# Routed experts one attention iteration later, and other engines for the sums with expert rows

**Profile.** The page is one execution under the profiler, slowest core; times in us unless marked ns, Lnnn a source line. Parts: engine busy times, 40 slices in busy tenths (PEclk is TensorE's granted clock), DMA queues, the critical chain, the costliest instruction groups (busy, mean ns, idle before and its releaser), DMA issues.

```text
span 204.4 us, 7088 instructions
## 1 busy us (share of the span) xinstructions
PE 190.6 (93%) x2329; PEld 152.0 (74%) x2329; DVE 137.7 (67%) x490; ACT 132.9 (65%) x319; POOL 92.4 (45%) x127
## 2 busy tenths in 40 slices
PE   6899999999999999994999999999999999999933
PEld 6476676665666666662799999999999999666612
DVE  5889996778978777774244555555555454678993
ACT  3288878798767777775265566566556556577630
POOL 4748730000477777772015445445545545522500
PEclk9999999999999999999699999999999999999996
DMA  4720499500964911112667778778887611177045
GB/s 128 237 94 14 135 227 205 81 5 0 282 202 132 284 62 62 58 55 59 176 166 184 181 194 222 201 208 218 206 215 209 200 42 42 39 235 260 0 138 198
DMA packets 28242, 29.92 MB, mean 146 GB/s; under 512 B 4000, under 2 KB 20928, under 8 KB 28208
## 3 DMA queue, kind: packets, MB, share of 16 engines
q1 hardware_dynamic: 25936, 24.79, 47.1%
q0 software_dynamic: 2272, 4.69, 6.6%
HBM read 20.02 MB, written 9.45 MB: 144 GB/s over the span
## 4 chain that ended last, share of the span: by engine, by line
PE 62%; POOL 15%; DVE 8%; issue 8%; ACT 3%; DMA 2%; POOLq 0%; DVEq 0%; ACTq 0%
PE feat L727 18%; POOL sorted_x L457 15%; PE o_bank L741 9%; PE feat L741 8%; PE kv_bank L613 3%; PE feat L596 3%; PE feat L578 3%; PE feat L508 3%; PE feat L509 3%; PE feat L525 2%; PE o_bank L641 1%; PE o_bank L519 1%; PE feat L519 1%; DVE pk_tok L1108 1%; PE feat L715 1%
## 5 line engine op out<-in xcount | busy, mean ns | idle before, releaser
L895 ACT ACTIVATE q_all<-feat,b_T 128x128 f32<-128x128 f32 x156 | 44.5, 369 | 31.0 <-PE feat L727 31.0
L483 POOL DMA_INDIRECT token_y<-k_all,slots_all x39 | 37.3, 957 | 46.2 <-DVE k_all L1202 45.5
L457 POOL DMA_INDIRECT sorted_x<-rows_all,place_i x32 | 30.9, 965 | 35.1 <-issue 35.1
L727 PE MATMUL feat<-v_all,w_slot 128*128 128x128 f32 x312 | 42.3, 279 | 0.3 <-issue 0.3
L727 PEld LDWEIGHTS feat<-v_all,w_slot 128*128 128x128 f32 x312 | 38.8, 195 | 1.0 <-issue 1.0
L741 PE MATMUL o_bank<-w_sb,q_all 128*128 x160 | 21.2, 275 | 0.0
L1194 DVE SCALAR_TENSOR_TENSOR gated_b<-b_all,slots_all,out_row 128x128 f32<-128x128 f32 x39 | 13.8, 354 | 10.7 <-issue 10.7
L741 PE MATMUL feat<-w_sb,q_all 128*128 x152 | 20.1, 275 | 0.0
L835 ACT ACTIVATE k_feat<-feat 128x512 f32<-128x512 f32 x16 | 9.5, 596 | 16.1 <-PE feat L578 16.1
L741 PEld LDWEIGHTS o_bank<-w_sb,q_all 128*128 128x128 f32 x160 | 19.4, 192 | 0.0
L578 PE MATMUL feat<-rw_bd,k_all 32*128 32x256 f32 x256 | 18.3, 400 | 0.2 <-ACT q_feat L848 0.2
(11 more groups left out here) (152 smaller groups left out, 312.8 us busy)
## 6 DMA issues: line engine op xcount, KB each, us to landing
w_slot<-in_w SPq DMA_DIRECT2D x39, 256.0 KB, 3.2
sorted_x<-ones_f SPq DMA_DIRECT2D x4, 650.0 KB, 11.7
x_all<-in_x SPq DMA_DIRECT2D x7, 256.0 KB, 4.3
slots_all<-sorted_x SPq DMA_DIRECT2D x23, 65.0 KB, 3.1
out<-x_all SPq DMA_DIRECT2D x5, 256.0 KB, 2.5
w_sb<-token_y SPq DMA_DIRECT2D x3, 256.0 KB, 3.1
w_sb<-token_y SPq DMA_DIRECT2D x1, 768.0 KB, 7.1
out<-x_all SPq DMA_DIRECT2D x6, 128.0 KB, 2.1
```

What stands on the lines that cost most here:

```text
L457: pool.indirect_dma_start(sorted_x, bass.IndirectOffsetOnAxis(ap=place_i[:, t:t + 1], axis=0), rows_all[:, t, :], None).then_inc(x_moved, 16)
L483: pool.indirect_dma_start(token_y, bass.IndirectOffsetOnAxis(ap=slot_rows[j % SLOT_RING][:, D + 1:XW].bitcast(I32), axis=0), y_sb[j % Y_RI ...
L727: ins = pe.matmul(bank[:, a * P:(a + 1) * P], w1_slot[j % W1_RING][:, a * P:(a + 1) * P], xsT[j % X_RING][:, :], start=True, stop=True)
L895: act.activation(hidden_T[j % H_RING][:, a * P:(a + 1) * P], hid_bank[j % HID][:, a * P:(a + 1) * P], ACT.Gelu, bias=b1_T[:, bass.ds(e * I ...
```

**Old kernel.**

| | us |
|---|---|
| median of 3 runs | 207.31 (205.75 to 207.41) |
| the profiled execution: its time | 206.17 |
| its span in the trace | 204.4 |
| PE busy in the span | 190.6 (93%) |
| DVE busy | 137.7 (67%) |
| ACT busy | 132.9 (65%) |
| POOL busy | 92.4 (45%) |

**Computes.**

```python
xn = layernorm(x)                                     # x: (16, 256, 128)
q, k, v = heads(xn @ Wq + bq), heads(xn @ Wk + bk), heads(xn @ Wv + bv)
qp, kp = relu(q @ rw) + EPS, relu(k @ rw) + EPS       # per head, 8 -> 64
kv = einsum('bhsf,bhsd->bhfd', kp, v)
attn = einsum('bhsf,bhfd->bhsd', qp, kv) / (einsum('bhsf,bhf->bhs', qp, kp.sum(2)) + EPS)
probs = softmax(xn @ wr + br); e = top1(probs); gate = p1 / (p1 + p2)
ffn = gate * (gelu(xn @ w1[e] + b1[e]) @ w2[e] + b2[e])   # w1: 128x512, w2: 512x128
out = x + attn @ Wo + bo + ffn
```

**Modification.** Three things are changed. `SPLIT` is 14 instead of 13, so that attention iteration 13 runs ahead of the experts, with the PSUM banks of the experts renamed to suit. All eight sums of a pair of batches with its expert rows are made by GpSimd, in the order 5, 6, 7, 0, 1, 2, 3, 4, and `token_y` is loaded in four transfers. For batches 13, 14 and 15, TensorE first multiplies the finished row sum by the identity into the PSUM bank of the projection (`rows_to_bank`), the projection accumulates on it, and ScalarE copies the bank to `x_all`; the three `residual` calls of VectorE are gone.

```diff
@@ -42,7 +42,7 @@
 FILLS = -(-SLOTS // PADS)
 PARTS = [(0, 2), (2, 8), (8, AHEAD)]
 FIRST_MOVES = 4
-SPLIT = 13
+SPLIT = 14
 KF_MOVES = {i: 2 for i in range(FIRST_MOVES + 1, SPLIT)}
 QF_MOVES = {i: 2 for i in range(FIRST_MOVES, SPLIT - 1)}
 W2_AT = 5
@@ -59,8 +59,9 @@
 ONES = [0, 6, 12, NBATCH]
 MASK_STEPS = 6
 EARLY = 4
-YT_LOADS = [(10, 12), (0, 2), (12, 16), (8, 10), (2, 8)]
-POOL_PAIRS = [0, 1, 2, 3]
+YT_LOADS = [(10, 12), (12, 16), (0, 4), (4, 10)]
+PAIRS = [5, 6, 7, 0, 1, 2, 3, 4]
+ON_ACT = NBATCH - 3
 LN_EPS = 1e-5
 EPS = 1e-6
 
@@ -191,10 +192,12 @@
         kv_bank = kv_ps_t[:, 0:2 * (P + 1)].rearrange("p (a n) -> p a n", a=2)
         o_bank, wo_bank = o_ps_t[:, :], o_ps_t[:, 0:K * D]
         kt_bank, tail_wo_bank = feat[1][:, 0:512], feat[1][:, 512:512 + K * D]
-        last_bank, last_wo_bank = feat[0][:, 0:512], feat[1][:, 0:K * D]
-        hid_bank = [feat[2][:, 0:I], feat[0][:, 0:I], feat[0][:, I:2 * I]]
-        xsT_bank = [feat[2][:, I:I + P], kv_ps_t[:, 0:P]]
-        y_bank = [o_ps_t[:, 0:D], feat[1][:, 0:D]]
+        last_bank = feat[0][:, 0:512]
+        last_wo_bank = [feat[2][:, 0:K * D], feat[2][:, 512:512 + K * D]]
+        keyed, queried, queried_too = feat[(SPLIT + 1) % 3], feat[(SPLIT + 2) % 3], feat[SPLIT % 3]
+        hid_bank = [keyed[:, 0:I], queried[:, 0:I], queried[:, I:2 * I]]
+        xsT_bank = [keyed[:, I:I + P], kv_ps_t[:, 0:P]]
+        y_bank = [o_ps_t[:, 0:D], queried_too[:, 0:D]]
 
         zeroed = sem("zeroed")
         ones_made = sem("ones_made")
@@ -228,7 +231,7 @@
         pk_turned, inv_ready, tok_scaled, tok_ready = sem("pk_turned"), sem("inv_ready"), sem("tok_scaled"), sem("tok_ready")
         r_ready, out_stored = sem("r_ready"), sem("out_stored")
         yt_in = [sem(f"yt_in{n}") for n in range(len(YT_LOADS))]
-        y_added, pool_added = sem("y_added"), sem("pool_added")
+        y_added, r_act = sem("y_added"), sem("r_act")
         slot_in = [sem(f"slot_in{u}") for u in range(SLOT_RING)]
         x_part_in = [sem(f"x_part_in{n}") for n in range(len(PARTS))]
         w1_in = [sem(f"w1_in{u}") for u in range(W1_RING)]
@@ -261,7 +264,7 @@
 
         def projected_bank(b):
 
-            return wo_bank if b < TILED else {12: kv_ps_t[:, 0:K * D], NBATCH - 1: last_wo_bank}.get(b, tail_wo_bank)
+            return wo_bank if b < TILED else {12: kv_ps_t[:, 0:K * D], 14: last_wo_bank[0], 15: last_wo_bank[1]}.get(b, tail_wo_bank)
 
         def v_rows(at):
             return strided(v_all[:, at, 0:1], [(VS, K), (2 * DK, H + 1), (1, DK)])
@@ -362,7 +365,8 @@
                 sp.dma_start(out_b[lo:hi].rearrange("b p n -> p b n"), x_all[:, lo:hi, :]).then_inc(out_stored, 16)
 
             def store_summed(b):
-                sp.wait_ge(r_ready, b + 1)
+                sp.wait_ge(r_ready, min(b + 1, ON_ACT))
+                due(sp, r_act, b + 1 - ON_ACT)
                 store(b, b + 1)
 
             sp.wait_ge(placed, 3)
@@ -379,22 +383,16 @@
                 sp.wait_ge(y_out[j % Y_RING], 16 * (j // Y_RING + 1))
             for n, (lo, hi) in enumerate(YT_LOADS):
                 sp.dma_start(y_tok[:, lo:hi, :], token_y_b[lo:hi].rearrange("b p n -> p b n")).then_inc(yt_in[n], 16)
-            store_summed(10)
-            sp.wait_ge(pool_added, 1)
-            store(0, 2)
-            store_summed(11)
-            sp.wait_ge(pool_added, 2)
-            store(2, 4)
-            store_summed(12)
-            sp.wait_ge(y_added, 4)
-            store(8, 10)
-            sp.wait_ge(pool_added, 3)
-            store(4, 6)
-            store_summed(13)
-            sp.wait_ge(pool_added, 4)
-            store(6, 8)
-            store_summed(14)
-            store_summed(15)
+            sp.wait_ge(y_added, 1)
+            store(10, 11)
+            for n in PAIRS[3:]:
+                sp.wait_ge(y_added, PAIRS.index(n) + 1)
+                store(2 * n, 2 * n + 2)
+                if n == PAIRS[5]:
+                    store_summed(11)
+                    store_summed(12)
+            for b in range(ON_ACT, NBATCH):
+                store_summed(b)
             sp.wait_ge(out_stored, 16 * stores[0])
 
         @block.gpsimd
@@ -485,11 +483,11 @@
 
             for j in range(SLOTS):
                 put(j)
-            for n in POOL_PAIRS:
-                pool.wait_ge(r_ready, 2 * n + 2)
+            for n in PAIRS:
+                pool.wait_ge(r_ready, SPLIT - 3)
                 yt_loaded(pool, 2 * n)
                 pool.tensor_tensor(x_all[:, 2 * n:2 * n + 2, :], x_all[:, 2 * n:2 * n + 2, :], y_tok[:, 2 * n:2 * n + 2, :],
-                                   ALU.add).then_inc(pool_added, 1)
+                                   ALU.add).then_inc(y_added, 1)
 
         @block.tensor
         def _(pe):
@@ -654,12 +652,16 @@
                                             attn_T[b % 2][:, k * P + GD * j:k * P + GD * (j + 1)], wo_sb[:, :],
                                             start=True, stop=True)
                 else:
-                    if b in (13, 14):
-                        pe.wait_ge(r_ready, 12 if b == 13 else 14)
                     for k in range(K):
                         ins = pe.matmul(bank[:, k * D:(k + 1) * D], attn_T[b % 2][:, k * P:(k + 1) * P], wo_sb[:, :],
-                                        start=True, stop=True)
+                                        start=b < ON_ACT, stop=True, skip_group_check=b >= ON_ACT)
                 ins.then_inc(wo_ps, 1)
+
+            def rows_to_bank(b):
+                if b == ON_ACT:
+                    pe.wait_ge(r_ready, ON_ACT - 1)
+                pe.wait_ge(y_added, PAIRS.index(b // 2) + 1)
+                pe.matmul(projected_bank(b), ident[:, :], x_all[:, b, :], start=True, stop=False, skip_group_check=True)
 
             pe.wait_ge(rw_in, 16 * H)
             pe.wait_ge(qk_saved, 2 * LATE)
@@ -769,9 +771,10 @@
             out_project(12)
             outputs(14)
             outputs(15)
-            out_project(13)
-            out_project(14)
-            out_project(15)
+            for b in range(ON_ACT, NBATCH):
+                rows_to_bank(b)
+            for b in range(ON_ACT, NBATCH):
+                out_project(b)
 
         @block.scalar
         def _(act):
@@ -915,6 +918,9 @@
             q_relu_second(15)
             save_outputs(14)
             save_outputs(15)
+            for b in range(ON_ACT, NBATCH):
+                act.wait_ge(wo_ps, b + 1)
+                act.activation(x_all[:, b, :], projected_bank(b), ACT.Copy).then_inc(r_act, 1)
 
         @block.vector
         def _(dve):
@@ -1080,16 +1086,6 @@
                 dve.tensor_scalar(q_feat[s][:, NC // 4:NC // 2, :].rearrange("p c n -> p (c n)"), first[:, 512:1024],
                                   0.0, None, ALU.max).then_inc(q_dve, 1)
 
-            adds = [0]
-
-            def add_y(n):
-                if 2 * n + 2 <= 10:
-                    dve.wait_ge(r_ready, 2 * n + 2)
-                yt_loaded(dve, 2 * n)
-                adds[0] += 1
-                dve.tensor_tensor(x_all[:, 2 * n:2 * n + 2, :], x_all[:, 2 * n:2 * n + 2, :], y_tok[:, 2 * n:2 * n + 2, :],
-                                  ALU.add).then_inc(y_added, 1)
-
             def out_bias(b):
                 dve.wait_ge(kv_ready, 2 * (b + 1))
                 due(dve, pk_ready, 2 * (b - 2))
@@ -1098,7 +1094,8 @@
 
             def residual(b):
                 dve.wait_ge(wo_ps, b + 1)
-                due(dve, y_added, adds[0])
+                if b >= SPLIT - 3:
+                    dve.wait_ge(y_added, PAIRS.index(b // 2) + 1)
                 bank = projected_bank(b)
                 dve.tensor_tensor(x_all[:, b, :].rearrange("p (k d) -> p k d", k=K), bank.rearrange("p (k d) -> p k d", k=K),
                                   x_all[:, b, :].rearrange("p (k d) -> p k d", k=K), ALU.add).then_inc(r_ready, 1)
@@ -1163,8 +1160,6 @@
                 if i == 3:
                     pick_rows()
                     turn_tokens(0)
-                if i == NBATCH - 2:
-                    add_y(5)
                 if 4 <= i < NBATCH - 1:
                     residual(i - 4)
                 if i >= 3:
@@ -1176,9 +1171,6 @@
                 if i == 5:
                     compare_slots()
                 mask_kv(i)
-                if i == NBATCH - 1:
-                    add_y(6)
-                    add_y(7)
 
             def save_xsT(j):
                 dve.wait_ge(xsT_ps, j + 1)
@@ -1227,16 +1219,12 @@
             residual(11)
             scale_tokens(13)
             residual(12)
-            add_y(4)
             turn_tokens(14)
             invert_sums(14)
             scale_tokens(14)
             turn_tokens(15)
-            residual(13)
             invert_sums(15)
             scale_tokens(15)
-            residual(14)
-            residual(15)
 
 
 _NAMES = ["x", "Wq", "bq", "Wk", "bk", "Wv", "bv", "Wo", "bo", "rw", "w1", "b1", "w2", "b2", "wr", "br"]
```

**Estimate beforehand.** The prediction took GpSimd's scatter to bound the kernel ahead of the experts and VectorE to be the chain behind the last iteration. It summed 207.3 - 4.9 - 2.0 = 200.4 us, with 8 in 10 for 198.2 to 203.2 us.

**Outcome.** Run time went down by 2.7%.

The kernel after takes 201.19 us (median of 4 runs, 201.12 to 201.49), against 207.17 us before (205.75 to 207.41). The ratio is 0.9728, with a 95% interval of 0.9683 to 0.9773: 2.7% faster. The profiled execution took 201.21 us, its span is 199.2 us. Beside the experiments the kernel before ran 19 times; three of those runs, of 209.14 us and more, were in a slower state, and the other 16 have a median of 207.38 us (206.05 to 208.54), with which the experiments are compared.

A forecast was written before the change was run, and what follows sets the result against it.

The forecast's parts named there:

- The front: Up to the experts' end: iteration 13 covers TensorE's 3.2 us idleness and 1.7 us of slow clock, 4.9 us gained.
- The tail: Behind the experts' end: VectorE loses about 2.1 us of sums and 0.4 us of residual, counted as 2.0 us gained.
- GpSimd's eight sums: Behind the experts: 10.6 us, ending about 17 us after them, before the last projection at some 22 us; off the chain.
- The rival named in the forecast: Behind the experts: GpSimd and VectorE collide at SBUF, sums take twice 1.32 us, about 210 us; chance of slower 0.03.
- TensorE's identity products: Behind the experts, batches 13 to 15: the three products fall into TensorE's idle time; no separate size given.
- ScalarE's copies: Behind the experts: ScalarE's last copy replaces a VectorE operation of the same size.

**Why the prediction was right in its total and wrong in its tail.**

The main cause of the gain is the order of the work: attention iteration 13 now runs while the sorted rows are still on their way, and with that alone the kernel took 203.29 us against 207.38 us, about 4 of the 6 us measured. Below, the front is the execution up to the experts' end, and the tail is the rest.

**The front, forecast 4.9 us, measured 4.5 us: right.** The forecast said that the moved iteration covers TensorE's wait of 3.20 us for the first slot of sorted rows and about 1.7 us lost to the clock behind it, because the scatter does not depend on where the experts stand. In the trace the wait is gone, the granted clock from 98 to 103 us is 1.00 instead of 0.66 (its levels are 1.2 and 2.4 GHz), and the experts end at 175.41 instead of 174.85 us though 5.05 us more stand ahead of them. Half of the 0.56 us lay in that execution ahead of the change: the same matmuls of iteration 12 start at 90.16 instead of 89.88 us, and counted from there the front gave 4.8 us. The two parts are shown apart as well: with the wait filled by idle transposes in the kernel before, the clock stayed at 1.00 and the experts ended 1.50 us earlier. That leaves about 3 us for the wait itself.

**The tail, forecast 2.0 us, measured 0.7 us: the term that was mis-sized.** The forecast took VectorE's sums and a residual off the chain and put the cost of GpSimd's eight sums at nothing, since they end long before the last projection. They do end early, and no store waits for them at the end; but while one runs, a VectorE operation that reads two operands from SBUF does not get on. A bias of two columns took 1.05 us instead of 0.15 and ended 0.03 us after the sum; products of 0.41 us took 1.09, 1.04 and 0.82 us, all on the chain. With the sums cut to one column (which leaves the expert rows out of the output) and every transfer left in place, products took 0.42 us and biases 0.15 us throughout, and the kernel took 199.84 instead of 201.19 us. Its tail is 2.2 us shorter than that of the kernel before less the moved iteration, so that the sums on GpSimd take 1.4 to 1.5 us back. The Trainium skill, "SBUF — State Buffer", section "Who interferes with whom", says that a VectorE instruction with two SBUF inputs contends with a GpSimd instruction that reads SBUF, and one with at most one SBUF input, outside the two-port modes, does not. The trace agrees in both, with the bias at 1.05 us and with the residual, one operand of which is in PSUM, at 0.35 us during a sum.

**A term that the forecast did not have.** That the tail without GpSimd's sums comes near the forecast's 2.0 us is partly luck, for 0.5 us of its 2.2 are not VectorE's. In the kernel before, TensorE waited 3.13 us for VectorE's residual ahead of the last two projections, and the last one took 1.22 us at a granted clock of 0.52; in the kernel after the waits are 1.03 and 1.21 us, and the last one takes 0.71 us at 1.00. So an estimate from these rows gives VectorE's part as 1.7 us without GpSimd's sums beside it, and as 0.2 us with them.

**The rival named in the forecast** was this collision, but with the wrong size: it had GpSimd's sums twice as long, VectorE's iterations stretched by them, and the end waiting for them, at 210 us. The sums kept their 1.3 us and the end did not wait for them; only VectorE paid, by 1.4 us.

**The rest of the tail.** The forecast let TensorE's identity products fall into its idle time; they did so only in part. They took 1.56 us together and put the projection of batch 13, whose operand was ready at 191.23 us, off to 192.28; but the next one still waited 1.03 us for VectorE, so they stayed off the chain. ScalarE's copies of 0.38 us replaced VectorE's residuals of 0.39, as forecast. The new sums are still worth having: without them, at the new order, the kernel took 203.29 us, 2.1 us more (1.9 us in the tails of the traces). Most of it lies in the last two projections, which then wait 3.43 us for VectorE's residual and take 2.33 us at a clock of 0.50. At the old order the new sums alone gained 1.0 us (206.36 us).

**The total:** 200.4 us were forecast, 201.19 us measured. A gain of 6.9 us was forecast; the medians show 6.0, the two spans 5.2, because the profiled execution of the kernel before took 206.17 us, 1.0 us under its median. So the forecast is off by 1.7 us in the traces that explain it and by only 0.8 us in the measured time: part of its closeness is luck.

**What to carry to other kernels.**

When an engine waits for a long transfer chain, look for work of that engine that stands behind it and can go ahead; it fills the wait and keeps the clock that would fall in it. Here 4.5 of the 5.05 us moved were gained in this way. Then look at the end too: with the order alone the tail grew by 1.2 us, until the sums were moved as well. When sums are moved from VectorE to GpSimd, do not count only whether they end in time: read which VectorE operations with two SBUF operands run beside them, and charge each up to the length of one GpSimd instruction (here 1.3 us; the most that one lost was 1.04 us). An operand in PSUM spared that here. The trace of the kernel before had one such product, 0.67 us instead of 0.42 beside GpSimd's sums, from which the cost could have been read ahead.

**What was not expected of the hardware.**

A VectorE operation on 128x2 elements, 0.15 us long, took 1.05 to 1.19 us when a GpSimd sum of 128x512 was running, so the small size of the VectorE operation does not protect it. VectorE's own sums can meet GpSimd's as well: with TensorE's wait filled by transposes, the experts ended 1.50 us earlier and GpSimd's last three sums began 0.88 us later, and two VectorE sums then ran beside them and took 2.44 instead of 1.35 us; why the rows for GpSimd landed later there is open. And the lower clock came late: in the kernel before, the projection right behind TensorE's wait of 3.13 us still took 0.68 us at a granted clock of 1.00, and only the one behind it took 1.22 us at 0.52.
